# The order of products of 128 and of 64 rows in the gate and the projection of an attention's output stage

### What is the reference?

```python
# end of the attention (B = 16 images, 256 tokens, width 192)
out = layer_norm(out, post_norm_weight, post_norm_bias)
out = gelu_tanh(hidden_states @ Wg) * out
return out @ Wo
...
h = _layernorm(h + _L0_attn_ref(h, ...), axis=-1)
h = _layernorm(h + _L0_ffn_ref(h, ...), axis=-1)   # 8 experts, 192 -> 256 -> 192
```

### Which lines change?

The gate issues its four products of 128 rows for all four units, and then the four of 64 rows. The projection issues the four products with `WoA`, the four with the identity on `hA`, then the four with `WoB` and the four with the identity on `hB`. Two units share a bank of PSUM; the flag `start` is now set by the bank's first product only and `stop` by its last.

```diff
 gate(s):
-                    for k in range(2):
-                        for m in range(2):
-                            j = 2 * k + m
-                            o = turn[f"gate{k}"][:, m * W:(m + 1) * W]
-                            nc.tensor.matmul(o, hA[s.par][:, j, :], WgA[:], start=True, stop=False)
-                            q = nc.tensor.matmul(o, hB[s.par][:, j, :], WgB[:], start=False, stop=True)
-                        q.then_inc(side_pe, 1)
+                    out = lambda j: turn[f"gate{j // 2}"][:, (j % 2) * W:(j % 2 + 1) * W]
+                    for j in range(GU):
+                        nc.tensor.matmul(out(j), hA[s.par][:, j, :], WgA[:], start=(j % 2 == 0), stop=False)
+                    for k in range(2):
+                        for j in (2 * k, 2 * k + 1):
+                            q = nc.tensor.matmul(out(j), hB[s.par][:, j, :], WgB[:], start=False, stop=(j % 2 == 1))
+                        q.then_inc(side_pe, 1)
...
 h(s):
-                    for k in range(2):
-                        for m in range(2):
-                            j = 2 * k + m
-                            c = slice(j * P, (j + 1) * P)
-                            o = h_bank[k][:, m * W:(m + 1) * W]
-                            nc.tensor.matmul(o, oTA[:, c], WoA[:], start=True, stop=False)
-                            nc.tensor.matmul(o, oTB[:, c], WoB[:], start=False, stop=False)
-
-                            nc.tensor.matmul(o[:, 0:P], hA[g.par][:, j, :], ident[:], start=False, stop=False)
-                            q = nc.tensor.matmul(o[:, P:W], hB[g.par][:, j, :], ident[0:WB, 0:WB], start=False, stop=True)
-                        q.then_inc(side_pe, 1)
+                    out = lambda j: h_bank[j // 2][:, (j % 2) * W:(j % 2 + 1) * W]
+                    tokens = lambda j: slice(j * P, (j + 1) * P)
+                    for j in range(GU):
+                        nc.tensor.matmul(out(j), oTA[:, tokens(j)], WoA[:], start=(j % 2 == 0), stop=False)
+                    for j in range(GU):
+                        nc.tensor.matmul(out(j)[:, 0:P], hA[g.par][:, j, :], ident[:], start=False, stop=False)
+
+                    for j in range(GU):
+                        nc.tensor.matmul(out(j), oTB[:, tokens(j)], WoB[:], start=False, stop=False)
+                    for k in range(2):
+                        for j in (2 * k, 2 * k + 1):
+                            q = nc.tensor.matmul(out(j)[:, P:W], hB[g.par][:, j, :], ident[0:WB, 0:WB], start=False,
+                                                 stop=(j % 2 == 1))
+                        q.then_inc(side_pe, 1)
```

### What does the profiler show before the change?

How to read it: one execution, slowest core, us unless ns; L and a number is a source line. 1 busy time by engine, 2 the same in 40 slices (tenths; PEclk the granted TensorE clock), 3 DMA queues, 4 the chain that set the end, 5 groups by cost and what they waited for, 6 DMA issues and landing times. The chain is left out here.

```text
span 1444.1 us, 68005 instructions
## 1 busy us (share of the span) xinstructions
PE 1206.3 (84%) x29360; PEld 898.9 (62%) x29360; DVE 1031.0 (71%) x2860; ACT 547.2 (38%) x1037; POOL 130.4 (9%) x97
## 2 busy tenths in 40 slices
PE   4393789888888888888888664999999999999994
PEld 2132577777777777777776542566667676766663
DVE  2315688999999999899999546444858486865656
ACT  1232444655565655465655200232332322222220
POOL 6500000000000000000000033311202020200000
PEclk9585688999999999899999655599999899999998
DMA  5020132233223332332233271101010110000000
GB/s 111 12 84 22 42 132 96 100 131 131 103 93 131 131 115 87 124 131 88 108 131 131 74 197 33 33 0 34 1 44 2 44 33 11 11 1 12 1 11 23
DMA packets 82714, 101.02 MB, mean 70 GB/s; under 512 B 11288, under 2 KB 61593, under 8 KB 82649
## 3 DMA queue, kind: packets, MB, share of 16 engines
q1 hardware_dynamic: 81082, 97.83, 20.0%
q0 software_dynamic: 1568, 2.36, 0.7%
HBM read 21.23 MB, written 12.88 MB: 24 GB/s over the span
## 5 line engine op out<-in xcount | busy, mean ns | idle before, releaser
L1543 PEld LDWEIGHTS out_bank<-up,Z 128*128 128x128 f32 x1024 | 169.2, 190 | 28.6 <-issue 26.9
L1543 PE MATMUL out_bank<-up,Z 128*128 128x192 f32 x1024 | 176.8, 326 | 1.3 <-DVE acc L1777 1.3
L1617 ACT ACTIVATE Z<-out_bank 128x512 f32<-128x512 f32 x128 | 75.7, 597 | 245.0 <-PE out_bank L1531 244.8
L1530 PE MATMUL out_bank<-H2TA,downA 128*128 128x512 f32 x256 | 134.8, 608 | 0.1
L1531 PE MATMUL out_bank<-H2TB,downB 65*128 65x512 f32 x256 | 132.7, 599 | 0.0
L1777 DVE SCALAR_TENSOR_TENSOR acc<-out_bank,gates,acc 128x192 f32<-128x192 f32 x224 | 80.7, 411 | 70.1 <-PE out_bank L1543 66.3
L719 PE MATMUL scan_psum<-QT,W_old 32*64 32x32 f32 x3072 | 68.9, 240 | 38.1 <-DVE st L990 31.7
L719 PEld LDWEIGHTS scan_psum<-QT,W_old 32*64 32x64 f32 x3072 | 65.6, 145 | 45.3 <-issue 45.3
L814 ACT ACTIVATE G2bd<-G2v,own_quarter 128x192 f32<-128x192 f32 x128 | 47.7, 443 | 116.8 <-DVE G2v L1109 116.8
L1531 PEld LDWEIGHTS out_bank<-H2TB,downB 65*128 65x128 f32 x256 | 49.2, 192 | 63.1 <-issue 63.1
L1777 DVE SCALAR_TENSOR_TENSOR acc<-out_bank,gates,h 128x192 f32<-128x192 f32 x32 | 11.9, 412 | 93.2 <-PE out_bank L1543 93.2
(11 more groups left out here) (256 smaller groups left out, 2662.0 us busy)
## 6 DMA issues: line engine op xcount, KB each, us to landing
W_held<-W_new SPq DMA_DIRECT2D x64, 384.0 KB, 3.2
W_old<-W_held SPq DMA_DIRECT2D x64, 384.0 KB, 3.0
X2T_kept<-X2Tr SPq DMA_DIRECT2D x32, 384.0 KB, 2.7
q<-Qs SPq DMA_DIRECT2D x32, 96.0 KB, 1.6
G_kept<-G2v SPq DMA_DIRECT2D x32, 96.0 KB, 2.7
attn<-scan_out SPq DMA_DIRECT2D x32, 96.0 KB, 2.3
O<-attn SPq DMA_DIRECT2D x8, 384.0 KB, 3.6
Qr<-q SPq DMA_DIRECT2D x8, 384.0 KB, 4.3
```

The source lines that it names most:

```text
L1530: nc.tensor.matmul(o, downA[:, w], H2TA[x.par][:], start=True, stop=False)
L1543: q = nc.tensor.matmul(o, Z[:, c % 4, j * P:(j + 1) * P], up[:, c, :], start=(d == 0), stop=(d == 1))
L1617: nc.scalar.activation(Z[:, c % 4, :], z_bank(c)[:, :], ACT.Gelu).then_inc(act_done, 1)
```

### How fast was the old version?

| what | value |
|---|---|
| time, median of 3 runs | 1444.69 us (1438.42 to 1447.12) |
| profiled execution | 1445.93 us, span 1444.1 us |
| TensorE (PE) busy | 1206.3 us, 84% of the span |
| VectorE (DVE) busy | 1031.0 us, 71% |
| ScalarE (ACT) busy | 547.2 us, 38% |
| first gate starts | 851.4 us after the start of the span |
| mean granted clock of TensorE | 0.895 of full speed |

### What did the forecast say?

The prediction took TensorE to set the pace in the output stage once the experts run. Savings of 17.4 + 6.8 = 24 us there and 6 us earlier sum to 30 us, giving 1414 us, between 1405 and 1427.

### Faster or slower?

Change in run time: -2.9%.

The kernel after takes 1399.48 us (median of 4 runs, 1397.65 to 1403.0), the kernel before 1441.56 us (4 runs, 1437.27 to 1447.12). The ratio is 0.9709, with a 95% interval from 0.9664 to 0.9753: 42 us or 2.9% less. The profiled execution took 1400.66 us.

What follows compares the result with a forecast made beforehand.

Steps and rivals of the forecast that it cites:

- The mechanism of the cost: In gates and projections, 0.195 us for each change of row count between products, as the next weights seem not loaded ahead.
- the early term: Two projections and three gates before the experts run, at granted clock 0.50: about half of 13 us saved, 6 us.
- The late term: With the experts running, six projections save 2.9 us each and five gates 1.35 each: 24 us, all on the path.
- The way to no gain: 64-row weights can't load ahead behind each other; the rest becomes waits and reloads: 1440 us; chance 0.08 for within 1%.

### Why was the prediction wrong?

The forecast was 1414 us (1405 to 1427) by a gain of 30 us from 1444.69; the time was 1399.48 us by a gain of 42 from 1441.56. So about 12 us of the miss are gain that the sum lacked, and the rest is the kernel before, whose time came out 3 us lower. The mechanism of the cost held; the early term was too small, and what the change does to the clock was missing from the sum. The kernel got faster mainly because fewer products follow one of another row count: that gives 31.8 of the 41.0 us that the traces account for (21.4 late, 10.4 early). The other 9.2 are TensorE's clock, which is higher in the sorted order.

**The main cause holds.** The forecast put 0.195 us for each product on the change between products of 128 and of 64 contracted rows, as weights that are not loaded ahead. With the old order kept and the 64 rows padded to 65 with a row of zeros, the kernel took 1399.5 us, as with the sorted order, and a projection 4.40 us in place of 7.26. The weight load of a 65-row product then starts 0.10 to 0.16 us ahead of its matmul; at a change to 64 rows both start together. The Trainium skill's page "TensorEngine Tiling (Array Packing)", section Key Properties, says "Changing tiling mode (not just tile) drains the TensorE", and the list under Available Configurations has 64 rows as a mode of its own and nothing between 64 and 128. The rows fit that: 0.18 us a change at full clock ((7.26 - 4.40) / 16) where the forecast had 0.195, taking 65 rows as free of it.

**The late term was about right.** The forecast took 6 x 2.9 + 5 x 1.35 = 24 us for the rounds with experts. The trace shows projections of 4.70 us (2.56 less) and gates of 2.98 us (1.20 less): 6 x 2.56 + 5 x 1.20 = 21.4 us, a little less. The sorted projection had been forecast at 4.1 to 4.5 us, in a sum that counts one of the two changes that it keeps. No wait took the gain back: TensorE stayed busy 449 of 450 us. The way to no gain, that 64-row weights cannot be loaded ahead behind each other, did not come: from 64 to 64 rows the load starts 0.16 us ahead, and eight records take 1.40 us on 64 rows, 1.39 on 128.

**The failed step: the early term, counted as half of 13 us.** "There the stage waits from engine to engine, and I count about half" gave 6 us. With the sorted order in the first three rounds alone the kernel took 1424.96 us, 16.0 us less than 1441.0. Two things make it up:

- Behind the first two gates all of the saved TensorE time lay on the path. From the first transposes of the normed output to the first expert product, at a granted clock of 0.50 both times, TensorE was busy 44.42 us before and 33.96 with 65 rows, and the stretch took 51.19 and 40.78 us: 10.4 us less. The first two gates gave nothing: the transposes start 41.15 us after the last instruction of VectorE in the scan before (883.21 - 842.06), and 41.12 after the change (878.55 - 837.43). The waits of one engine for another were real, but behind that point each ran through a gate or a projection.
- The clock rose earlier, which the sum left out. In the sorted kernel the same stretch took 38.49 us at a mean clock of 0.66, at least 2.3 us beyond the 10.4, and the first four expert products ran at 1.00 in 3.55 us, where before they took 5.77 at 0.61. That is 4.5 us. Neither shows when the early rounds keep the old order: there the stretch took 51.07 us at 0.50 and the four products 5.75.

**The second missing term: the clock in the late rounds.** The forecast took the late rounds at full clock, and the clock as unaffected by the change. In the trace of before the clock fell from 1.00 to 0.50 (2.4 to 1.2 GHz) inside one projection, and it and the four products behind it took 15.49 us in place of 7.26 + 3.55, a loss of 4.7 us. With each late projection issued four times in the old order the clock fell in five of six and the kernel took 1658.19 us; in the sorted order it never fell and the kernel took 1483.91. So the alternation costs the clock, and the sorting gives it back. The Trainium skill's page "TensorE: Matmul & The Clock Gate", Part 1, says the default state is throttled and activity releases the throttle. The rows fit that, and add that a TensorE shown busy without a gap can still lose its clock.

From the first transposes of the normed output to the end of the span, 560.9 us before and 520.4 after, the traces differ by 40.5 us; what they differ by ahead of that lies in code that the change does not touch.

| part | forecast | from the traces |
|---|---|---|
| late changes of row count | 24 | 21.4 |
| early, on the path at the low clock | 6 | 10.4 |
| early, clock rises sooner | 0 | 2.3 + 2.2 |
| late, clock no longer falls | 0 | 4.7 |
| sum | 30 | 41.0 |

The split of the early 12.7 us into 10.4 and 2.3 leans on the 65-row kernel, which pays no change at all, so the clock's part is a lower bound. That kernel's clock did not rise earlier, so why it does in the sorted order stays open. The late 4.7 us is of one execution; in another with the late part in the old order the clock fell twice, so this term varies from run to run. Why the alternation lowers the clock, when the records show no idle time, stays open.

### What carries over to other kernels?

Look in the timeline for products whose successor has another class of rows: where a product of 192 columns starts 0.52 us before such a successor and 0.33 us before one of its own kind, sort the products, or pad 64 rows to 65 with a zero row, which brought the same 1399.5 us without any new order. Price such a change at the clock of each stage, and look at the granted clock too: here the alternation cost it although no idle time shows, and removing it paid a second time. In a stage of waits from engine to engine, follow the chain through each product before counting it half: here two gates gave nothing, and all that the third gate and the two projections saved was on the path.

### What did the runs show of the hardware?

- A product of 65 rows behaves as one of 128 toward its neighbours (1.10 us for the four products of a unit, against 1.82 with 64 rows): one more row is cheaper.
- A change of row count costs about as much as one weight load (0.18 to 0.195 us, where a load's record in the expert product lasts 190 ns), and 0.3 us at the lower clock, where products of 192 columns start 0.94 us apart in alternation and 0.64 with 65 rows.
- The granted clock fell to 0.50 inside alternating projections with no idle time in the records, and came back in the expert products of 512 columns that follow (in the trace before it was 0.50 from about 1127 to 1136 us). In all traces with the late projections in the old order issued once or twice, there were five falls in 18 projections; with sorted or 65-row products, none in 18.
